# Last expert layer: one turning for two experts' rests, and a last output product of 72 columns

**Profile.** One profiled execution on the slowest core, in us unless ns is written; L12 is line 12 of the kernel. 1 busy time (PEld: TensorE's weight loads), 2 busy tenths in 40 slices (PEclk: granted clock), 3 DMA queues, 4 the chain that ended last, 5 costly groups with the idle time before them and its releaser, 6 DMA issues. The chain is left out here.

```text
span 3258.7 us, 46897 instructions
## 1 busy us (share of the span) xinstructions
PE 2897.2 (89%) x14020; PEld 2132.3 (65%) x14021; DVE 1895.9 (58%) x3602; ACT 1430.0 (44%) x2987; POOL 660.4 (20%) x736
## 2 busy tenths in 40 slices
PE   6795789975998889999689999999999999579997
PEld 4795455535886679999556666666666666345664
DVE  4414464405555454443588888888888888363333
ACT  1232634431221114544447777767666777321111
POOL 0133101111442200000201111111111111106776
PEclk8797889995999879999789999999999999879999
DMA  1342000002332010000000001010000000035776
GB/s 39 122 148 86 9 20 15 15 1 91 102 103 79 15 40 27 26 13 1 24 21 17 23 15 33 19 23 15 23 21 17 23 15 17 1 70 151 163 163 140
DMA packets 147165, 158.11 MB, mean 49 GB/s; under 512 B 36816, under 2 KB 121702, under 8 KB 146726
## 3 DMA queue, kind: packets, MB, share of 16 engines
q1 hardware_dynamic: 109318, 94.41, 10.5%
q0 software_dynamic: 21280, 37.93, 5.3%
q10 hardware_dynamic: 16416, 24.12, 2.2%
HBM read 105.77 MB, written 29.84 MB: 42 GB/s over the span
## 5 line engine op out<-in xcount | busy, mean ns | idle before, releaser
L2022 ACT ACTIVATE l3a_pt_hi<-l3a_banks 128x512 fp32r<-128x512 f32 (+2 forms) x640 | 382.0, 597 | 322.2 <-PE l3a_banks L1968 255.0
L2129 DVE TENSOR_TENSOR l3a_pt_lo<-l3a_pt,l3a_pt_hi 128x512 fp32r<-128x512 f32 (+2 forms) x640 | 464.0, 730 | 95.5 <-ACT l3a_pt L2023 91.3
L2023 ACT ACTIVATE l3a_pt<-l3a_banks 128x512 f32<-128x512 f32 (+2 forms) x640 | 378.1, 591 | 0.0
L2103 DVE TENSOR_REDUCE l3a_maxima<-l3a_banks 128x1 f32<-128x1178 f32 x256 | 351.1, 1374 | 3.0 <-PE l3a_banks L1919 1.4
L1968 PE MATMUL l3a_banks<-l3a_pt_hi,l3a_v 128*65 128x512 f32 (+2 forms) x640 | 286.4, 447 | 8.1 <-ACT l3a_out L2037 7.3
L1978 PE MATMUL l3a_banks<-l3a_q,l3a_k 128*128 128x512 f32 (+2 forms) x640 | 257.2, 402 | 7.7 <-DVE l3a_q L2066 5.0
L1979 PE MATMUL l3a_banks<-l3a_q,l3a_k 72*128 72x512 f32 (+5 forms) x640 | 254.1, 397 | 0.0
L1968 PE MATMUL l3a_banks<-l3a_pt_hi,l3a_v_lo 128*65 128x512 f32 (+2 forms) x640 | 252.6, 395 | 0.0
L1968 PE MATMUL l3a_banks<-l3a_pt_lo,l3a_v 128*65 128x512 f32 (+2 forms) x640 | 252.6, 395 | 0.0
L1919 PE MATMUL l3a_banks<-l3a_k,l3a_q 128*128 128x512 f32 (+1 forms) x768 | 216.8, 392 | 16.7 <-DVE l3a_maxima L2103 15.4
L2157 POOL PARTITION_BROADCAST l3a_shared<-l3a_inverse x65 | 62.1, 955 | 624.2 <-issue 624.2
(11 more groups left out here) (584 smaller groups left out, 6060.0 us busy)
## 6 DMA issues: line engine op xcount, KB each, us to landing
l3f_w<-in_L_ffn_w SPq DMA_DIRECT2D x96, 256.0 KB, 3.7
l0f_w<-in_L_ffn_W ACTq DMA_DIRECT2D x12, 1024.0 KB, 6.5
l1f_w<-in_L_ffn_W ACTq DMA_DIRECT2D x18, 512.0 KB, 5.1
l2f_w<-in_L_ffn_w SPq DMA_DIRECT2D x16, 512.0 KB, 4.3
l3a_q<-l3a_q SPq DMA_DIRECT2D x64, 128.0 KB, 2.3
l3a_k<-l3a_k SPq DMA_DIRECT2D x64, 128.0 KB, 2.3
l0f_w<-in_L_ffn_W SPq DMA_DIRECT2D x4, 1024.0 KB, 7.2
l1f_w<-in_L_ffn_W SPq DMA_DIRECT2D x6, 512.0 KB, 8.5
```

What stands on the lines that cost most here:

```text
L2022: act.activation(a.pt_hi[0:rows, n % a.pt_slots, :], a.st_bank[0:rows, n % 2, :], ACT.Exp, bias=bias, scale=scale)
L2023: act.activation(a.pt[0:rows, n % 4, :], a.st_bank[0:rows, n % 2, :], ACT.Exp, bias=bias, scale=scale).then_inc(a.exped, 1)
L2103: dve.tensor_reduce(a.maxima[:, n:n + 1], banks.rearrange("p a b -> p (a b)")[:, 0:KEYS], AX.X, ALU.max).then_inc(a.maxed, 1)
L2129: dve.tensor_tensor(a.pt_lo[0:rows, slot, :], a.pt[0:rows, n % 4, :], a.pt_hi[0:rows, slot, :].bitcast(F32), ALU.subtract).then_inc(a.lo_m ...
```

**Timings so far.**

| | before |
|---|---|
| time, median of 3 runs | 3260.16 us (3257.28 to 3265.87) |
| the profiled execution's own time | 3260.37 us |
| its span in the trace | 3258.7 us |
| mean granted TensorE clock | 0.924 |
| PE / DVE / ACT / POOL busy | 2897.2 / 1895.9 / 1430.0 / 660.4 us |
| hidden products of the experts, PE L3009 | 512 instructions, 144.7 us |
| output products, 128 and 64 columns, PE L3019 | 256 and 128 instructions, 80.8 and 41.3 us |
| turnings of whole pieces, PE L2997 | 128 instructions, 26.3 us |
| turnings of rests, PE L2999 | 64 instructions, 17.4 us |
| row additions, POOL L2913 | 96 DMAs issued, 147.8 us |
| row fetches in the loop, POOL L2877 | 64 DMAs issued, 63.7 us |
| elsewhere: products of 128 and of 72 columns over 512, PE L1978 and L1979 | 402 and 397 ns each |

**Reference program.**

```python
E, K, CAP_FACTOR = 32, 4, 1.25
w, idx = _gate(xf, wg)
cap = max(1, int(CAP_FACTOR * N * K / E))          # 320
...
xe = xp[buf_tok].reshape(E, cap, DIM)
h = jax.nn.silu(jnp.einsum('ecd,edh->ech', xe, w1)) * jnp.einsum('ecd,edh->ech', xe, w3)
out = jnp.einsum('ech,ehd->ecd', h, w2) * buf_w.reshape(E, cap, 1)
y = jnp.zeros((N + 1, DIM), x.dtype).at[buf_tok].add(out.reshape(E * cap, DIM))[:N]
z = jax.nn.silu(xf @ sw1) * (xf @ sw3) @ sw2
return (y + z).reshape(shape)
```

**Modification.** The two rests of a pair are turned together, as one tile of 128 partitions and 128 columns for each half of the features, when the pair's first expert is turned. `xt` becomes one tile in which the second expert's rest lies right behind the first expert's 320 columns, and DVE copies 384 columns for the first expert and 256 for the second. The last output product of each expert takes 72 columns of `hidden`: for the first expert 8 cleared spare columns follow the rest; for the second, whose rest comes first, the 8 are the first of its next piece. Only 64 of the 72 output rows are used. ACT no longer waits for the turning, and PE waits for the rests once for each pair.

```diff
--- before.py
+++ after.py
@@ -2757,6 +2757,8 @@
     REST = PIECES[WHOLE][1]
     PAIRS, AT_ONCE = E // 2, 4
     TABLE = E * PIECE_COLUMNS
+    WIDE = REST + 8
+    IN_HIDDEN = ((0, P, 2 * P), (REST, REST + P, 0))
     ENTRIES = TILES * K
     COLUMN_CHUNK = 16
     FAR = 65536.0
@@ -2788,8 +2790,8 @@
         rest_weight, rest_tile = sb("rest_weight", [REST, 2, PAIRS]), sb("rest_tile", [P, D])
         token_index, row_weight = sb("token_index", [P, 2, PIECE_COLUMNS], I32), sb("row_weight", [P, 2, WHOLE])
         z_silu, z_hidden = (chip.xn[:, n:n + 4, :].rearrange("p (f a) d -> p f (a d)", f=FC) for n in (0, 4))
-        x_rows, xt = sb("x_rows", [P, 2, WHOLE, ROW]), sb("xt", [P, 2, DC, CAP])
-        silu, hidden, y_rows = sb("silu", [P, FC, CAP]), sb("hidden", [P, FC, CAP]), sb("y_rows", [P, 2, 3, D])
+        x_rows, xt = sb("x_rows", [P, 2, WHOLE, ROW]), sb("xt", [P, DC, 2 * CAP])
+        silu, hidden, y_rows = sb("silu", [P, FC, CAP]), sb("hidden", [P, FC, CAP + 8]), sb("y_rows", [P, 2, 3, D])
 
         rest_flat = at_lane[:].bitcast(F32).rearrange("p n l -> p (n l)")[:, 0:PAIRS * ROW]
         rest_rows = rest_flat.rearrange("p (i r) -> p i r", r=ROW)
@@ -2808,6 +2810,7 @@
         x_loaded = [sem("x_loaded0"), sem("x_loaded1")]
         rest_loaded = [sem(f"rest_loaded{q}") for q in range(PAIRS // AT_ONCE)]
         rest_indexed, rest_ready, rest_kept, passed = sem("rest_indexed"), sem("rest_ready"), sem("rest_kept"), sem("passed")
+        spare_cleared = sem("spare_cleared")
         block = stack.enter_context(nc.Block())
 
         def load_expert(sp, e, u):
@@ -2854,6 +2857,7 @@
         @block.gpsimd
         def _(pool):
             pool.sem_inc(y_free, 2)
+            pool.memset(hidden[:, :, CAP:CAP + 8], 0.0).then_inc(spare_cleared, 1)
             iota = dict(allow_small_or_imprecise_dtypes=True)
             pool.memset(empty[:], 0.0).then_inc(zeroed, 1)
             pool.wait_ge(zeroed, 1)
@@ -2988,15 +2992,15 @@
 
             def turn_rows(e, u, i):
                 pe.wait_ge(x_loaded[u], i * (16 * WHOLE) + 16 * WHOLE)
-                pe.wait_ge(rest_kept, i + 1)
-                pe.sem_inc(passed, 1)
+                if u == 0:
+                    pe.wait_ge(rest_kept, i + 1)
+                    pe.sem_inc(passed, 1)
                 pe.wait_ge(xt_kept, e * DC + 1)
-                rest = slice(u * REST, (u + 1) * REST)
                 for c in range(DC):
                     for j, (at, n) in enumerate(PIECES[0:WHOLE]):
-                        pe.transpose(p_xt[:, c, at:at + n], x_rows[:, u, j, c * P:(c + 1) * P], chip.ident[:])
-                    at, n = PIECES[WHOLE]
-                    ins = pe.transpose(p_xt[:, c, at:at + n], rest_tile[rest, c * P:(c + 1) * P], chip.ident[rest, rest])
+                        ins = pe.transpose(p_xt[:, c, at:at + n], x_rows[:, u, j, c * P:(c + 1) * P], chip.ident[:])
+                    if u == 0:
+                        ins = pe.transpose(p_xt[:, c, 2 * P:3 * P], rest_tile[:, c * P:(c + 1) * P], chip.ident[:])
                 ins.then_inc(x_turned, 1)
 
             def run(e, u, i, more):
@@ -3006,7 +3010,7 @@
                 for f in range(FC):
                     for k, w in ((0, w1), (2, w3)):
                         for c in range(DC):
-                            ins = pe.matmul(p_h[:, k + f, 0:CAP], w[:, u, c, f * P:(f + 1) * P], xt[:, u, c, :],
+                            ins = pe.matmul(p_h[:, k + f, 0:CAP], w[:, u, c, f * P:(f + 1) * P], xt[:, c, u * CAP:(u + 1) * CAP],
                                             start=c == 0, stop=c == DC - 1)
                     ins.then_inc(h_done, 1)
                 if more or u == 0:
@@ -3014,13 +3018,15 @@
                 pe.wait_ge(y_kept, e * 3 + 1)
 
                 for f, j in ((0, 0), (0, 2), (1, 0), (1, 2), (0, 1), (1, 1)):
-                    at, n = PIECES[j]
+                    at, n = IN_HIDDEN[u][j], P if j < WHOLE else WIDE
                     pe.wait_ge(h_kept, e * FC + (f + 2))
                     ins = pe.matmul(p_y[0:n, j // 2, j % 2 * D:j % 2 * D + D], hidden[:, f, at:at + n], w2[:, u, f, :],
                                     start=f == 0, stop=f == FC - 1)
                     if f == FC - 1:
                         ins.then_inc(y_done, 1)
 
+            pe.wait_ge(spare_cleared, 1)
+            pe.sem_inc(passed, 1)
             pe.wait_ge(z_added, TILES // 2)
             pe.sem_inc(y_done, 1)
             turn_rows(0, 0, 0)
@@ -3057,7 +3063,6 @@
                     act.wait_ge(h_kept, e * FC + 1)
                     act.activation(silu[:, f, :], p_h[:, f, 0:CAP], ACT.Silu).then_inc(silu_kept, 1)
                 if more and u == 0:
-                    act.wait_ge(x_turned, e + 2)
                     act.wait_ge(rest_ready, i + 2)
                     act.sem_inc(passed, 1)
                     keep_rests(i + 1)
@@ -3166,7 +3171,8 @@
             def keep_xt(e, u):
                 dve.wait_ge(x_turned, e + 1)
                 for c in range(DC):
-                    dve.tensor_copy(xt[:, u, c, :], p_xt[:, c, 0:CAP]).then_inc(xt_kept, 1)
+                    columns = slice(0, 3 * P) if u == 0 else slice(3 * P, 2 * CAP)
+                    dve.tensor_copy(xt[:, c, columns], p_xt[:, c, 0:columns.stop - columns.start]).then_inc(xt_kept, 1)
 
             def keep_meta(e, u, free):
                 dve.wait_ge(x_turned, e + 1)
@@ -3180,7 +3186,7 @@
                 for f in range(FC):
                     dve.wait_ge(silu_kept, e * FC + (f + 1))
                     dve.wait_ge(y_done, e * 3 + 1)
-                    dve.tensor_tensor(hidden[:, f, :], silu[:, f, :], p_h[:, 2 + f, 0:CAP], ALU.mult).then_inc(h_kept, 1)
+                    dve.tensor_tensor(hidden[:, f, 0:CAP], silu[:, f, :], p_h[:, 2 + f, 0:CAP], ALU.mult).then_inc(h_kept, 1)
                 if more or u == 0:
                     keep_xt(e + 1, 1 - u)
                 dve.wait_ge(y_free, e + 1)
```

**Forecast.** TensorE bound the expert loop at 8.77 us per expert; at 7.45, GpSimd's 8.14 would limit. 19 us from some 30 experts, perhaps 4 at the end, less 2 or 3, gave 20 us less: 3240 us, range 3231 to 3249.

**Outcome.** The edit hardly moved the run time (-0.47%).

| | before | after |
|---|---|---|
| time, median of 5 runs | 3261.02 us (3257.28 to 3265.87) | 3246.87 us (3241.46 to 3251.41) |
| ratio to before | | 0.9953, 95% interval 0.9937 to 0.9969 |
| span of the profiled execution | 3258.7 us | 3249.7 us |
| output products, PE busy | 80.8 + 41.3 us | 72.2 + 39.0 us |
| turnings of rests, PE busy, count | 17.4 us, 64 | 8.7 us, 32 |

The account below looks back on a forecast made before the run.

Parts of the forecast that it names:

- TensorE's gain: Expert loop: output products 3.47 to 2.59 us, turnings 0.99 to 0.55, so TensorE needs 7.45 us per expert, 1.32 less.
- GpSimd as the limit: Expert loop: GpSimd, issuing three additions and two fetches per expert, becomes the limit at a floor of about 8.14 us.
- The step that was mis-sized: Expert loop: with GpSimd limiting at 8.14 us, 0.63 us gained for each of some 30 experts, 19 us.
- The sum: Whole kernel: 19 us from the loop, perhaps 4 at the end, less 2 or 3 for landings: 20 us less.
- The end: Last two experts: no fetches and rows ready, perhaps 4 us more gain; awaited landings of additions may take back 2 or 3.
- A clock that falls because TensorE idles: Expert loop: clock falls to 0.81, TensorE needs 9.2 us per expert, kernel 3274 us; slower by over 0.3% given 0.03.
- A product of 72 columns that still counts as partial: Output products: 72 columns remain a partial tile, only turnings gain, about 3246 us; no chance of its own given.

**Why the prediction was right.**

The forecast was 3240 us, 3231 to 3249, by way of a TensorE that gets 1.32 us quicker for each expert and a GpSimd that then sets the limit. The time was 3246.87 us, 14.2 less than before (ratio 0.9953) where 20 were expected. The direction and the range held, the latter with 2 us to spare, and GpSimd did become the limit, but above its floor; the gain was overstated by about 6 us.

**The main cause.** TensorE lost 1.3 us of work for each expert, since changes between full tiles (128 rows or columns) and partial ones (64) went away. Of that only about 0.4 us came through, 8.80 to 8.39 us for an expert over 29 experts, 11.9 us in all, as GpSimd, which issues five indirect DMAs for each expert, cannot go under 8.14 us, and a circle through the landing of fetched rows held it at 8.39. When the changed kernel's turnings were moved behind the first two output products, which gives that circle 0.87 us of slack, it took 3240.35 us and 8.15 for an expert.

**TensorE's gain: right.** The step put the 0.88 us of the output products down to changes of tile, forecast 2.59 us for them and 0.55 for the turnings, and 7.45 us in all. The trace shows 2.61 and, by turns, 0.66 and 0.44 us. When the additions of the rests were left out, so that GpSimd had time to spare, TensorE ran without a gap at 7.46 us for an expert and the kernel took 3218.0 us. When the two 64-column products were only put side by side, on the kernel before, the output products took 2.95 us in place of 3.47 with the columns unchanged, so the price is that of the change, about 0.17 us each. The Trainium skill, page "TensorEngine Tiling (Array Packing)", section "Key Properties", says that changing the tiling mode, not merely the tile, drains TensorE. The runs fit this: one such change costs 0.17 us among float32 products of 256 columns. That the 0.17 us are a drain they do not show. A product of 72 columns behaved as a full tile.

**GpSimd as the limit: right, its floor too.** 8.14 us was worked out from one expert's time less GpSimd's idle time. With the turning moved behind the first two output products, or with the weight loads left out, an expert took 8.15 us in the mean, and the kernel 3240 and 3239 us.

**The step that was mis-sized.** The sum said that 0.63 us would be left for each of some 30 experts, 19 us: it took GpSimd's floor for its pace. Measured were 0.41 us, 11.9. What it left out is a chain that spans two experts: GpSimd's second row fetch for an expert, 4.1 to 4.8 us to its landing, turning, output products, weighting, additions, next second fetch. In the kernel after it is 9.74 us from the fetch to the additions and 6.88 to the fetch after them, 16.6 us for two experts at a landing of 4.18 us, and more at 4.79, against 16.3 by GpSimd's issues. In the kernel before it had no say: the second fetch landed 3.5 to 3.9 us after its issue, TensorE hardly waited for rows (1.5 us in all), and its own work took 17.54 for two. With the landing as it was before, 3.7 us in the median, the circle of the kernel after would take 16.6 - 4.18 + 3.7 = 16.1 us, an estimate, which is under GpSimd's 16.3; so by this estimate it is the later landing that kept GpSimd above its floor. That the landing belongs to the circle is shown twice. Without the weight loads the rows landed after 2.9 us instead of 3.7 (median of both fetches), and the pace was the floor. With the turning 0.87 us later the pace was the floor as well, with the loads in place and the rows landing after 4.1 us.

**The end: mis-sized, small.** Another 4 us were expected from the last two experts, less 2 or 3 for landings that have to be awaited, which leaves 1 to 2. From the 30th expert's additions to the last row added it was 21.56 us before and 20.71 after, 0.85 less: these additions wait for one another's landing, about 3.1 us from issue, whatever TensorE does.

**The sum as measured.** In the two profiles the loop's additions, from first to last, went from 276.8 to 264.1 us, 12.7 less: 11.9 + 0.85. The medians differ by 14.2. The remainder is within the spread of the runs, 3241 to 3251 us.

**The rivals.** A clock that falls because TensorE idles would have given 3274 us. TensorE is idle for 13.8 of 150 us in the loop, and the granted clock there is 1.00, so nothing of it happened. A product of 72 columns that still counts as partial would have given 3246 us, near the measured time, but the output products fell to 2.61 us, so this is not the reason. Nor was its price right: with 64 columns in the last products, and so with the gain of the turnings only, the kernel took 3262.6 us.

**Two halves, not additive.** With the turning ahead of the output products, joint turning alone took 3262.6 us and 72 columns alone 3258.7, neither one measurably better than before, and both together 3246.9. Each half alone makes TensorE just quick enough to wait for rows, and the fetches then land late (4.3 us and more in the chain of joint turning alone), so that the circle takes as long as TensorE did. The shape of the circle explains this, together with the weight loads, which SyncE starts as soon as TensorE has finished the output products. Before, at 3153.87 us, the second fetch went out 0.2 us ahead of the three loads, and such fetches landed in 3.5 to 3.9 us; in the kernel after, at 3140.27, it went out 1.1 us behind the first of them, and the 14 fetches with all three loads around them landed in 4.0 to 4.8. Without loads all landed in 2.8 to 2.9. So a quicker TensorE also moves the loads ahead of the fetch and makes its landing later. That is read from sorting the fetches of the traces; no run moved a load against a fetch and nothing else.

**A theory that fell in part.** In the changed kernel GpSimd adds the rest's rows last; with them first, which are ready a microsecond earlier, it should have come down to its floor. The kernel took 3248.8 us: the last addition then had 128 rows, landed later by 0.6 us, and the next expert's additions waited for it. GpSimd's cycle had two waits of nearly the same length, and shortening one made room for the other. The fetched rows also landed later, 4.2 us in the median against 3.7.

**What to carry to other kernels.**

When the limit moves from one engine to the next, don't take the next engine's own busy time for the new pace: follow a buffer once around, with the DMA landing at its measured time, and divide by the number of experts, or loop turns, that the circle spans. Ask also which transfers the quicker engine will start earlier, and whether they now go out ahead of the one that the circle waits for. Distances that alternate between two values are the mark of such a circle. If a change shows no gain by itself, try it together with what gives the circle slack, here two output products moved ahead of the wait for fetched rows; and on TensorE keep products of one tile shape together or make them a full tile.

**What the runs showed of the hardware.**

- A change between products with 128 and with 64 columns in the first operand costs TensorE about 0.17 us among float32 products of 256 columns (3.29 against 2.61 us for four changes, in the changed kernel with 64 columns put back). 72 columns cost as little as a full tile: twelve instructions, four of them with 72, take 2.59 to 2.61 us.
- An indirect addition of 64 rows keeps GpSimd for 1.42 to 1.44 us (1.47 or 1.48 where it is the first of the three) and one of 128 rows for 1.56 to 1.65, with at least 0.30 us before every issue: twice the rows cost about 0.1 to 0.2 us more.
- When GpSimd's additions wait for VectorE, about 0.63 us go by between the last step of the chain and its next issue (3149.38 to 3150.01), 0.33 more than between issues without a wait.
- A row fetch lands in 2.8 to 2.9 us without weight loads beside it, and in 4.0 to 4.8 us in the kernel after when three loads of 256 KB go out between 3 us before it and 1 us after it. The DMA share does not tell the two apart: at 0.75 the median was 3.7 us (the kernel after), at 0.78 it was 2.9 (the rests' additions left out).
